# The last batch's mixture of experts computed densely instead of routed, with a new order table

**Trace summary.** The page is one execution under the profiler, slowest core; times in us unless marked ns, Lnnn a source line. Parts: engine busy times, 40 slices in busy tenths (PEclk is TensorE's granted clock), DMA queues, the critical chain, the costliest instruction groups (busy, mean ns, idle before and its releaser), DMA issues. The chain is left out here.

```text
span 1065.5 us, 15670 instructions
## 1 busy us (share of the span) xinstructions
PE 825.4 (77%) x4984; PEld 462.4 (43%) x4984; DVE 704.9 (66%) x1394; ACT 578.4 (54%) x915; POOL 488.1 (46%) x623
## 2 busy tenths in 40 slices
PE   0446777797768988989899879988999875875576
PEld 0221122254324544546365346535654554663354
DVE  2666676566658897887797766866885562553663
ACT  1233665464456756875668746765577661362231
POOL 3142104301465566644845581458366647547201
PEclk9756997698989989999999999889999997787686
DMA  6345033425532626345444763161244146141001
GB/s 162 79 149 119 31 57 94 159 64 134 156 117 54 160 90 199 74 141 166 126 92 137 223 132 112 45 188 53 93 144 145 35 126 206 47 147 50 18 11 35
DMA packets 106748, 116.44 MB, mean 109 GB/s; under 512 B 16857, under 2 KB 85337, under 8 KB 105322
## 3 DMA queue, kind: packets, MB, share of 16 engines
q1 hardware_dynamic: 102010, 106.78, 35.9%
q0 software_dynamic: 4096, 8.40, 2.5%
q10 hardware_dynamic: 560, 0.26, 0.1%
HBM read 87.24 MB, written 27.77 MB: 108 GB/s over the span
## 5 line engine op out<-in xcount | busy, mean ns | idle before, releaser
L1628 DVE TENSOR_REDUCE negmax<-scores_for_max 128x2 f32<-128x1024 f32 x252 | 307.8, 1221 | 131.0 <-PE scores_for_max L991 102.2
L1342 ACT ACTIVATE probs<-scores 128x1024 f32<-128x1024 f32 x256 | 261.6, 1022 | 136.0 <-PE scores L1015 114.5
L1025 PE MATMUL weighted_values<-probs,vaug 128*32 128x512 f32 x1024 | 149.1, 657 | 1.9 <-ACT probs L1342 1.9
L991 PE MATMUL scores_for_max<-ks,qs 48*128 48x512 bf16 x504 | 106.3, 418 | 51.2 <-DVE negmax L1628 42.8
L1083 PE MATMUL expert_units<-xt,ring 128*128 128x128 f32 x840 | 128.1, 297 | 17.9 <-DVE mu L1785 10.1
L1083 PEld LDWEIGHTS expert_units<-xt,ring 128*128 128x128 f32 x840 | 110.1, 202 | 62.3 <-issue 56.9
L1015 PE MATMUL scores<-qs,ks 51*128 51x512 bf16 x512 | 105.5, 409 | 33.3 <-ACT probs L1342 26.2
L991 PEld LDWEIGHTS scores_for_max<-ks,qs 48*128 48x128 bf16 x504 | 24.7, 94 | 139.6 <-DVE negmax L1628 93.7
L2043 POOL DMA_INDIRECT xs_d<-xbn,rowpos x64 | 64.0, 1001 | 44.8 <-DVE rowpos L1759 27.4
L2052 POOL DMA_INDIRECT y<-ys_d,rowpos x64 | 64.5, 1009 | 36.6 <-issue 15.9
L1115 PE MATMUL shared_ab<-ring,mu 128*128 128x128 f32 x480 | 64.3, 289 | 2.6 <-ACT slot_rows L1458 1.4
(11 more groups left out here) (323 smaller groups left out, 1564.8 us busy)
## 6 DMA issues: line engine op xcount, KB each, us to landing
ring<-in_experts SPq DMA_DIRECT2D x120, 384.0 KB
slot_rows<-xs_d SPq DMA_DIRECT2D x8, 960.0 KB
ys_d<-slot_rows SPq DMA_DIRECT2D x24, 256.0 KB
parts_d<-parts SPq DMA_DIRECT2D x15, 384.0 KB
qs<-parts_d SPq DMA_DIRECT2D x14, 384.0 KB, 5.6
ks<-parts_d SPq DMA_DIRECT2D x14, 384.0 KB, 8.8
w<-in_L_ffn_w SPq DMA_DIRECT2D x16, 256.0 KB, 3.7
parts_d<-parts SPq DMA_DIRECT2D x15, 256.0 KB
```

The source lines that it names most:

```text
L991: last = nc.tensor.matmul(max_bank(b, g, n)[:, 512 * m:512 * (m + 1)], qs[at, b % 2, p, t * P:(t + 1) * P], ks[at, b % 2, p, :], start=Tru ...
L1025: last = nc.tensor.matmul(pv[32 * j:32 * j + 32, :], vaug[:, kt, PAIRS * (j // 2) + GP * g + j % 2, :], probs[:, kt % 2, j % 2, j // 2, :] ...
L1342: nc.scalar.activation(probs[:, kt % 2, j, :, :].rearrange("p m s -> p (m s)"), se[:, :], ACT.Exp)\
L1628: V.tensor_reduce(negmax[:, g % 2, :, n], max_bank(b, g, n)[:, :].rearrange("p (m s) -> p m s", m=2), AX, ALU.max, negate=True)\
```

**Timings so far.**

- time, median of 3 runs: 1,064.63 us (1,064.37 to 1,066.06)
- profiled execution, own time: 1,067.3 us
- span of its profile: 1,065.5 us
- TensorE busy: 825.4 us (77%)
- VectorE busy: 704.9 us (66%)
- ScalarE busy: 578.4 us (54%)
- GpSimd busy: 488.1 us (46%)
- indirect scatters, gathers on GpSimd: 64 and 64, mean 1,001 and 1,009 ns

**Reference program.**

```python
gate_logits = jnp.einsum('ble,en->bln', x, gate_kernel)
top_k_weights, top_k_indices = jax.lax.top_k(gate_logits, TOP_K)
softmax_probs = jax.nn.softmax(top_k_weights.astype(jnp.float32), axis=-1)
weights = jnp.zeros_like(gate_logits)
weights = weights.at[b_idx, l_idx, top_k_indices].set(softmax_probs)
layer_w0 = jnp.einsum('ble,neh->blnh', x, w0_kernel)
layer_w1 = jnp.einsum('ble,neh->blnh', x, w1_kernel)
layer_mult = jax.nn.silu(layer_w0) * layer_w1
intermediate = jnp.einsum('blnh,nhe->blne', layer_mult, wo_kernel)
output = jnp.einsum('blne,bln->ble', intermediate, weights)
```

**Patch.** For the last batch, stage B routes nothing: each of the 8 experts multiplies all 512 tokens. The normalised tokens `hb`, already transposed, are the moving operand of `w0` and `w1` (two products of 512 columns each, into the two-bank `scores` and `scores_for_max`); ScalarE and VectorE work on 1,024 columns at once. The weights of the 8 experts fill the 8 places of the ring, by transfers with fixed addresses. GpSimd multiplies the `wo` weights by the gate row `gb0` (`fold`), and VectorE adds each expert's result, times a weight for each token that is zero where the expert is not among the two, to the residual (`last_sum`). Ranking, placing, scatter, row loads, row turns, stores and gather of the last batch drop out. The other batches' steps are unchanged. The order table is new for every engine; a few of its entries are shown, values run through the batches in order (`pvT`, `up` and `down` have four a batch, `ldown` eight, of which only the last batch's do work).

```diff
+    ("B", "ldown"): [(e,) for e in range(NEX)],
+    ("B", "lacc"): [(e,) for e in range(NEX)],
+    ("B", "fold"): [(r,) for r in range(RING)],
...
-        ("C", "up"): dict(pe=(532, 557, 574, 592, 705, 738, 755, 762, 860, 868, 878, 890, 968, 978, 989, 1001, 1063,
-        1068, 1072, 1077, 1109, 1111, 1115, 1120, 1136, 1140, 1145, 1147, 1155, 1156, 1157, 1158), act=(299, 317, 329,
...
+        ("C", "up"): dict(pe=(554, 561, 569, 578, 683, 695, 703, 712, 809, 823, 830, 840, 930, 937, 945, 951, 1058,
+        1065, 1073, 1083, 1155, 1158, 1159, 1162, 1199, 1201, 1202, 1205, 1219, 1220, 1221, 1222), act=(276, 280, 286,
...
-        ("A", "pvT"): dict(pe=(107, 131, 152, 171, 203, 223, 256, 281, 329, 347, 383, 401, 442, 480, 504, 533, 576,
-        622, 636, 672, 717, 739, 768, 798, 840, 882, 918, 931, 986, 1014, 1038, 1062)),
...
+        ("A", "pvT"): dict(pe=(161, 185, 206, 229, 261, 281, 324, 344, 374, 411, 441, 472, 509, 544, 585, 610, 672,
+        682, 719, 752, 787, 819, 847, 888, 941, 979, 1000, 1009, 1052, 1094, 1121, 1154)),
...
-        ("B", "down"): dict(pe=(269, 272, 306, 325, 416, 419, 460, 474, 555, 565, 594, 615, 696, 702, 736, 753, 821,
-        825, 863, 875, 946, 958, 981, 998, 1060, 1067, 1080, 1087, 1108, 1110, 1119, 1124), act=(148, 150, 169, 179,
-        230, 233, 254, 263, 314, 322, 341, 351, 399, 404, 425, 436, 476, 479, 504, 514, 555, 564, 580, 590, 633, 640,
-        654, 657, 675, 678, 689, 693)),
...
+        ("B", "down"): dict(pe=(339, 355, 389, 399, 475, 489, 533, 537, 614, 626, 663, 668, 743, 748, 796, 803, 881,
+        885, 922, 934, 993, 996, 1021, 1047, 1112, 1120, 1135, 1146, 1148, 1149, 1150, 1151), act=(152, 160, 179, 184,
+        228, 236, 262, 265, 315, 322, 345, 348, 398, 402, 429, 434, 486, 490, 513, 521, 559, 562, 577, 591, 636, 643,
+        654, 660, 661, 662, 663, 664)),
...
+        ("B", "ldown"): dict(pe=(23, 24, 25, 26, 27, 28, 29, 30, 31, 32, 33, 34, 35, 36, 37, 38, 43, 44, 45, 46, 47,
+        48, 49, 50, 51, 52, 53, 54, 55, 56, 57, 58, 59, 60, 61, 62, 63, 64, 65, 66, 67, 68, 69, 70, 71, 72, 73, 74,
+        75, 76, 77, 78, 79, 80, 81, 82, 1173, 1175, 1179, 1186, 1191, 1192, 1196, 1197)),
...
             def fetch_weights(b, q):
 
+                if b == LAST:
+                    after(sp, "b_down", b - 1, TILE_GROUPS - 1 + q // 2)
+                    for e in range(2 * q, 2 * q + 2):
+                        sp.dma_start(ring[:, e // GROUP_TILES, e % GROUP_TILES, :], a["experts"][e])\
+                            .then_inc(sig[("b_we0", "b_we1")[e // GROUP_TILES]], 16)
+                    return
                 n = b * TILE_GROUPS + q
...
             def fetch_rows(b):
 
+                if b == LAST:
+                    return
...
+            def last_unit(e, dst, first):
+
+                for f in range(HALVES):
+                    last = nc.tensor.matmul(dst[:, f * S:(f + 1) * S],
+                                            ring[:, e // GROUP_TILES, e % GROUP_TILES, first + f * P:first + (f + 1) * P],
+                                            hb, start=True, stop=True)
+                return last
+
+            def expert_loaded(e):
+
+                after(pe, ("b_we0", "b_we1")[e // GROUP_TILES], LAST, 16 * (e % GROUP_TILES + 1))
+
             def w0(b, u):
+                if b == LAST:
+                    after(pe, "b_hT", b, 1)
+                    expert_loaded(u)
+                    if u == 0:
+                        after(pe, "a_exp", b, 32)
+                    after(pe, "b_u", b, u)
+                    last_unit(u, se, 0).then_inc(sig["b_w0"], 1)
+                    return
                 after(pe, "b_xt", b, u // HALVES + 1)
                 weights_loaded(pe, b, u // HALVES)
-                if u == 0 and b == LAST:
-                    after(pe, "a_exp", b, 32)
-                if b == LAST:
-                    after(pe, "b_u", b, max(u - 1, 0))
-                else:
+                after(pe, "b_mu", b, u)
+                unit(b, u, wp, 0).then_inc(sig["b_w0"], 1)
+
+            def w1_(b, u):
+                if b == LAST:
+                    after(pe, "b_hT", b, 1)
+                    expert_loaded(u)
+                    if u == 0:
+                        after(pe, "a_max", b, 32)
                     after(pe, "b_mu", b, u)
-                unit(b, u, w0p(b, u), 0).then_inc(sig["b_w0"], 1)
-
-            def w1_(b, u):
+                    last_unit(u, sm, HID).then_inc(sig["b_w1"], 1)
+                    return
                 after(pe, "b_xt", b, u // HALVES + 1)
                 weights_loaded(pe, b, u // HALVES)
-                if u == 0 and b == LAST:
-                    after(pe, "a_max", b, 32)
-                if b == LAST:
-                    after(pe, "b_mu", b, max(u - 1, 0))
-                else:
-                    after(pe, "b_u", b, u + 1)
-                unit(b, u, w1p(b, u), HID).then_inc(sig["b_w1"], 1)
+                after(pe, "b_u", b, u + 1)
+                unit(b, u, wp, HID).then_inc(sig["b_w1"], 1)
 
             def down(b, q):
+                if b == LAST:
+                    return
                 after(pe, "b_mu", b, HALVES * (q + 1))
                 bank_free(pe, M0_USES, b, "B", "down", q)
                 for j in range(tiles_in(q)):
@@ -1117,11 +1163,32 @@
                                                 start=(f == 0), stop=(f == HALVES - 1))
                 last.then_inc(sig["b_down"], 1)
 
+            def last_down(b, e):
+
+                if b != LAST:
+                    return
+                after(pe, "b_mu", b, e + 1)
+                after(pe, "b_wog", 0, e // GROUP_TILES + 1)
+                if e % 2 == 0:
+                    bank_free(pe, M0_USES, b, "B", "ldown", e)
+                elif e == 1:
+                    after(pe, "b_mu", b - 1, UNITS)
+                else:
+                    after(pe, "b_sc", b, e - 1)
+                for t in range(NT):
+                    at = slice(t * P, (t + 1) * P)
+                    for f in range(HALVES):
+                        last = nc.tensor.matmul(last_down_bank(e)[:, at], mu[:, (HALVES * e + f) % 4, at],
+                                                ring[:, e // GROUP_TILES, e % GROUP_TILES,
+                                                     2 * HID + f * D:2 * HID + (f + 1) * D],
+                                                start=(f == 0), stop=(f == HALVES - 1))
+                last.then_inc(sig["b_down"], 1)
+
...
+                if b == LAST:
+                    after(act, "b_u", b, u)
+                    nc.scalar.activation(th[:, :, :].rearrange("p a s -> p (a s)"), se[:, :], ACT.Tanh, scale=0.5)\
+                        .then_inc(sig["b_tanh"], 1)
+                    return
...
             def do_place(b):
 
+                if b == LAST:
+                    return
...
                 V.tensor_tensor(pw[:, 4, :, :], pw[:, 3, :, :], pw[:, 1, :, :], ALU.mult).then_inc(sig["b_pw"], 1)
+                if b == LAST:
+                    after(dve, "b_pw", b, 3)
+                    for c in range(2):
+                        V.tensor_tensor(mine[:, c, :, :], pick[:, c, :, :], pw[:, 3 + c, :, :].to_broadcast([P, NT, NEX]),
+                                        ALU.mult).then_inc(sig["b_t"], 1)
+                    after(dve, "b_t", b, 2)
+                    V.tensor_tensor(place[:, :, :], mine[:, 0, :, :], mine[:, 1, :, :], ALU.add).then_inc(sig["b_t"], 1)
+
+            def last_sum(b, e):
+
+                if b != LAST:
+                    return
+                after(dve, "b_down", b, e + 1)
+                if e == 0:
+                    after(dve, "b_t", b, 3)
+                    after(dve, "b_x2", b - 1, 1)
+                if e == NEX - 1:
+                    after(dve, "c_keep", b - 1, 1)
+                    after(dve, "c_xn", b - 1, 1)
+                    after(dve, "c_mv", b - 1, 1)
+                after(dve, "b_sc", b, e)
+                for t in range(NT):
+                    last = V.scalar_tensor_tensor(out=(x2 if e == NEX - 1 else y0)[:, t, :],
+                                                  in0=last_down_bank(e)[:, t * P:(t + 1) * P], scalar=place[:, t, e:e + 1],
+                                                  in1=y0[:, t, :] if e else x1[:, b % 2, t, :], op0=ALU.mult, op1=ALU.add)
+                last.then_inc(sig["b_x2" if e == NEX - 1 else "b_sc"], 1)
 
             def w0(b, u):
+                if b == LAST:
+                    after(dve, "b_tanh", b, u + 1)
+                    after(dve, "b_down", b, max(u - 1, 0))
+                    V.scalar_tensor_tensor(out=two_halves(mu, u), in0=th[:, :, :].rearrange("p a s -> p (a s)"), scalar=1.0,
+                                           in1=se[:, :], op0=ALU.add, op1=ALU.mult).then_inc(sig["b_u"], 1)
+                    return
                 if b == 0 and u == 0:
                     dve.wait_ge(s_md, 16)
                 after(dve, "b_tanh", b, u + 1)
```

(138 more changed lines are left out.)

254 lines of the change are left out of this document (98 added, 156 removed), and 100 rows, old and new, of tables (SLOTS, act).

**After the run.** The kernel now needs 4.3% less time.

| | before | after |
|---|---|---|
| time, median of 10 runs each | 1,064.59 us (1,058.72 to 1,071.42) | 1,020.23 us (1,011.62 to 1,027.75) |
| ratio, 95% interval | | 0.9568 [0.9534, 0.9602] |
| span of the profiled execution | 1,065.5 us | 1,022.1 us |
| start of the last attention group's turn | 854.06 | 876.51 |
| last batch's normalised tokens ready | 870.86 (16.8 later) | 894.74 (18.2 later) |

The kernel is 4.3% faster, 44 us. Of that, 46.0 us come from the expert stage (117.4 to 71.4) and 21.4 us from the second block behind it (77.3 to 55.9); attention, which ends 22.5 us later, and 1.4 us ahead of the normalised tokens take 23.9 us back. The sum is 43.5 us, the spans differ by 43.4 us. The ratio is taken over the executions in the fast state alone and the medians over all ten of each, so 4.3% and 44 us do not divide exactly.

A forecast was written before the change was run, and what follows sets the result against it. The prediction took a serial chain, not one engine, to bound the kernel from the last attention group's turn to the end. Attention's end 890 + tokens 17 + experts 63 + second block 73 gave 1,043 us, range 1,019 to 1,063.

The forecast's parts named there:

- The way to a slower kernel that was named: Attention absorbs earlier blocks badly, ends past 915; VectorE stretches the expert stage to 75 us: 1,080 us; slower given 0.14.
- The chain, not an engine, bounds the end: From the last attention group's turn at 854.06 us to the end, a serial chain binds, not one engine.
- Attention's end, estimated at 890: Batch 4's last block and batch 6's experts, 30 to 35 us of TensorE, move ahead; attention ends at 885 to 895.
- The 17 us from there to the normalised tokens: From the last attention's end to the last batch's normalised tokens: 17 us.
- Experts, 63 us: From the last batch's normalised tokens to its last expert sum: 60 to 65 us, entered as 63.
- the sum over 192: TensorE's added dense expert products, counted as some 192 times the 0.122 us of 128 columns: 23 us.
- the step that VectorE's work sets the stage: Last batch's expert stage: 31 us of VectorE, shared with some 25 us of other batches' blocks, gives 60 to 65 us.
- its two terms, 31 us for the experts and 25 beside them: VectorE in the expert stage: 31 us for eight experts, some 25 us more for batch 5's and 6's second blocks.
- The last batch's second block, 73 us: From the last expert sum to the end: 988 to 1,065 before, about 73 us after the change.
- With less beside it: Reason given for the last batch's second block, 988 to 1,065 before, taking about 73 us.

**Why the prediction had the direction right and the size wrong.**

The forecast was 1,043 us (1,019 to 1,063); the measured median is 1,020, just inside the lower edge. The gain was forecast as 22 us and is 44. The way to a slower kernel that was named, attention ending past 915 and VectorE stretching the expert stage to 75 us, did not come: attention ended near 877, and the stage took 71 with VectorE busy for 51 of it.

**Main cause of the gain.** The dense experts and the new table together take the last batch's route to DRAM and back off the chain that ends last, and put batch 6's gated block beside the last batch's experts instead of behind them. From the last batch's normalised tokens to its expert sum it took 117.4 us before and takes 71.4 us after; from there to the end 77.3 us before and 55.9 us after. Neither half does it alone: the dense experts in the old order made the kernel 3.3% slower, the routed ones in the new order only 1.3% faster, both together 4.3% faster. In the old order the first dense product stood 42 us behind its tokens, and 20 us behind its weights, since the waits of the route were filled with batch 5's and 6's work, which was still ahead of it in TensorE's order; the stage took 117.6 us, as with the route.

**The chain, not an engine, bounds the end: right, but the chain is not the last batch's alone.** TensorE's and VectorE's busy times over the whole kernel changed by 5.2 and 3.0 us, and the time by 44. Yet with the last batch's route taken out and the old order kept the stage was no shorter: other batches' work, fixed ahead of it in the engines' orders, belongs to the chain.

**Attention's end, estimated at 890 by 30 to 35 us of TensorE work moved ahead: mis-sized.** It came at 876.5, 22.5 us later than before. The window ahead of it shows the work: 681.27 us of TensorE before, 706.34 after, 25.1 us more, while the idle time ahead of it stayed near 171 us. So the step from moved work to a later attention held almost one for one; the amount moved was smaller than estimated. The 22.5 us are uncertain by some 5: in five other kernels with the same work up to there the turn started between 872.0 and 882.5.

**The 17 us from there to the normalised tokens: right**, 18.2 measured.

**Experts, 63 us: too short by 8.** One term was a row read wrongly. The row of the kernel before with 16 instructions in 1.95 us was taken for 16 products, 0.122 us each; it is eight `w1` products (four row tiles, two halves of the hidden width), two instructions each, so a product of 128 columns takes 0.244 us and the sum over 192 is 47 us, not 23. The lines of the dense products show 31.73 + 17.19 = 48.9 us. By the Trainium skill, page "FP8 and Floating Point Precision", section "TensorE Precision Notes", a true fp32 product goes through the array in four passes. The trace agrees: four `w0` and `w1` products of 512 columns took 3.46 us of TensorE at a granted clock of 1.00 (906.9 to 910.4 us), 0.86 us each, while on the page of the same execution 504 bf16 products of 512 columns in attention, one instruction each, took 104.8 us, 0.21 us each.

Yet this error cost little of the time. With half of the dense products' columns left out the stage took 68.2 us instead of 71.4, and the whole kernel was no faster (ratio 0.962 against 0.957). With VectorE's expert work halved the stage took 66.2, with both halved 61.05. What failed is the step that VectorE's work sets the stage: its two terms, 31 us for the experts and 25 beside them, were not too small (it was busy for 51.1 of the 71 us from 895 to 966), but it waited for the rest. What the sum left out is above all the opening: 29.7 us pass before the first expert sum starts. The gate's products, which give each token its experts' weights, stand behind three experts' products and batch 5's last products in TensorE's order and start at 912.16, 17.4 us after the tokens; VectorE then makes the gate weights, done at 920.08, and comes to the first sum at 924.45, 12.3 us after the gate's start. In the three kernels with halved work the gate started 15.8 to 17.1 us after the tokens and the first sum 11.3 to 13.1 us after that, so no halving cut the opening below 27.8 us.

**GpSimd was missing from the sum.** With 8 scatters and 8 gathers issued again, though nothing of the last batch waited for them, the ratio was 0.971 instead of 0.957, some 15 us. The scatters stood ahead of batch 6's combination on GpSimd, which then ended 16.2 us behind the last batch's tokens instead of 3.0; the opening grew from 29.7 to 43.3 us, the rest of the stage and the end stayed. So about a third of the 44 us needs GpSimd free of these transfers at that place, and it is batch 6 that feels them.

**The last batch's second block, 73 us: too long by 17, the largest miss.** "With less beside it" was valued at 4 us and is worth 21. The forecast itself had batch 6's second layer run beside the experts, but took next to nothing off the end for it. The new order alone brings the gain: with the routed experts kept and only the order changed the end took 53.9 us. What goes with the length of the end is how far batch 6 has come when the last batch's expert sum is done (times relative to that sum, one profile each):

| kernel | sum behind batch 6's gated block ends | batch 6's feed-forward net ends | from the expert sum to the end |
|---|---|---|---|
| dense experts, old order | 42.4 us later | 88.2 us later | 113.5 us |
| before | 9.5 us later | 49.7 us later | 77.3 us |
| after | 8.05 us earlier | 31.4 us later | 55.9 us |
| dense, new order, indirect transfers put back | 8.05 us earlier | 31.3 us later | 55.75 us |
| routed, new order | 28.7 us earlier | 28.3 us later | 53.9 us |

Batch 6's feed-forward net still runs beside the end in all five. When its gated block is also unfinished, those operations stand ahead of the last batch's in the engines' orders. These timeline rows of the kernel before show where the last batch's block stands behind its expert sum, done at 988.22 (norm, softmax product, out product):

```profile
998.95 1.08 DVE L1655 TENSOR_SCALAR xcn<-x,mv_c,rstd_c 128x128 f32<-128x128 f32 x4
...
1025.90 5.38 PE L1174 MATMUL shared_ab<-ring 128*128 128x256 f32 x16 [3.02 <-DVE ring L678]
...
1041.10 3.78 PE L1198 MATMUL expert_units<-wos,vg 128*128 128x128 f32 x16
```

and these of the kernel after, behind its sum at 966.16:

```profile
969.54 1.11 DVE L1731 TENSOR_SCALAR xcn<-x,mv_c,rstd_c 128x128 f32<-128x128 f32 x4
...
989.73 3.69 PE L1241 MATMUL shared_ab<-ring 128*128 128x256 f32 x16 [0.40 <-issue]
...
998.94 2.05 PE L1265 MATMUL expert_units<-wos,vg 128*128 128x128 f32 x16
```

The norm starts 10.7 us after the sum before and 3.4 after; the softmax product ends 43.1 and 27.3 us after it, the out product starts 52.9 and 32.8 us after it. The clock has a small share: the softmax and the out product took 5.38 and 3.78 us before and 3.69 and 2.05 after, 3.4 us less together; just behind the expert sum TensorE was granted 0.60 before (988 to 1,010) and 0.72 after (966 to 990).

In sum, measured minus forecast: attention −13.5, tokens +1.2, experts +8.4, last block −17.1, together −21 us of the span, near the 23 us by which the median missed.

**Left open.** The two kernels with one part alone have orders placed by hand; a better placing of either could change its time. What of the 25 us moved ahead of attention's end could stay behind it was not tried, nor an earlier place for the last batch's gate. That batch 6's unfinished gated block lengthens the end is read from the traces and fits all five kernels; no run moved that block alone.

**What to carry to other kernels.**

A long serial route is worth removing only as far as nothing is hidden under it: look which neighbour's block fills its waits, and move that block in the same change (here dense alone +3.3%, order alone −1.3%, both −4.3%). Price the end of a program by how much of the neighbour's work is still to be done when the last block starts, not by the last block's own length: with the neighbour's gated block done 8 us ahead or 9.5 us behind, the tail was 55.9 or 77.3 us. Before an "xN" row is divided by N, count how many products the code issues for it, and before an engine that is 90% busy is called the limit, halve its work: here that gave 3 us of 71.

**What the runs showed of the hardware that was not expected.**

- An fp32 product stands in the trace as two instructions: 32 products of 512 columns were 64 instructions in 31.73 us, 64 products of 128 columns 128 instructions in 17.19 us.
- The same end of the program took longer at a lower granted clock (0.50 would be 1.2 GHz throughout, 1.00 is 2.4 GHz). From the expert sum to the end the kernel after took 55.9 us at a mean of 0.82, the one with VectorE's expert work halved 57.05 at 0.76, with both halved 58.15 at 0.77, with half of the dense columns left out 58.75 at 0.73. The last gave back 2.9 of the 3.2 us that its stage had gained. Less work for TensorE in the stage is not the whole reason, as the second of these kernels had all its columns; what lowered the clock stays open.
- VectorE's product of two operands took 0.69 us for 512 columns and 1.22 us for 1,024, 0.16 us less than twice. Its sums from PSUM with a scalar for each row, 0.34 us each, took 1.12 us for four.
- Indirect scatters in a row occupied GpSimd for 0.96 us each with 0.30 us between, seven in 8.6 us, where nobody waited for their data; in the routed kernel with the new order, where the rows were needed, the figures were the same.
